# Attention and Winograd-style convolution on one core: head, statistics, gram sum and last rows reordered, outer row differences moved from GpSimd to VectorE

### What is the reference?

```python
def _gn(v, G=32, eps=1e-5):          # mean and variance over the 4 channels of a group and all pixels
    ...
    return ((g - m) / jnp.sqrt(s + eps)).reshape(v.shape)

# layer 0, linear attention on _gn(x)
qkv = einsum('bchw,oc->bohw', x, w_qkv)        # 4 heads of 32
k = softmax(k, axis=-1)                        # over the 16384 pixels
context = einsum('bhdn,bhen->bhde', k, v)
out = einsum('bhde,bhdn->bhen', context, q)
y = einsum('bchw,oc->bohw', out, w_out) + b_out
x = x + y
# layer 1, 3x3 convolution, padding 1
x = x + conv3x3(_gn(x), weight)
```

### Which lines change?

The head now multiplies 8 blocks instead of 11, waits for the identity alone before it transposes, and stages the last three blocks of image 0 in buffers of their own, so that all 16 loads are issued at once; the taps of the convolution are loaded after them. The gram sum of the pixels takes the split form (a high and a low part) in image 0 too, from block 8 on, two blocks at a time. The statistics of the later images are taken one block per step and begin four blocks earlier; their summing up stands at block 12, ahead of that block's gram product. The outer row differences go from GpSimd to VectorE. The last tile of the last image is summed in place and stored in two plain stores instead of a store and an accumulating store. The diff, cut to its core:

```diff
-                     + [("pair", n) for n in range(2)] + [("points", n) for n in range(3)])
+                     + [("pair", n) for n in range(2)] + [("e_block", n) for n in range(2)] + [("et", 0)])
...
-NATIVE_BLOCKS = 0
-
-HEAD_BLOCKS = 11
-FIRST_GROUPS = (tuple(range(HEAD_BLOCKS)),) + tuple((b,) for b in range(HEAD_BLOCKS, BLOCKS))
+HEAD_BLOCKS = 8
+FIRST_GROUPS = (tuple(range(HEAD_BLOCKS)),) + MOMENT_GROUPS[HEAD_BLOCKS // 2:]
...
-        out += [("take_near", t), ("far_rows", t)]
+        out += [("take_near", t)] + ([("far_rows", t)] if t < ALL_TILES - 1 else [])
...
-        out += [("row_end", t), ("edge", t), ("send", t)] if last else []
+        if t == ALL_TILES - 1:
+            out += [("first_rows", t), ("row_end", t), ("edge", t), ("last_row", t)]
+        elif last:
+            out += [("row_end", t), ("edge", t), ("send", t)]
...
+def stat_events(q, b):
+
+    i, j = (q + 1, b + 4) if b < 12 else (q + 2, b - 12)
+    return [("stat", i, j), ("load_stat", BLOCKS * (i - 1) + j + 2)] if i < IMAGES else []
...
+        out += [] if b < HEAD_BLOCKS else [("split", b)]
...
+        out += [("pivot", 2)] if b == 12 else []
+        out += stat_events(0, b) if b > 11 else []
...
+        if b == 12 and q + 1 < IMAGES:
+            out += [("moments", q + 1)]
+            out += [("pivot", q + 2)] if q + 2 < IMAGES else []
         out += [("scale_key", q + 1)] if q + 1 < IMAGES and b == 14 else []
...
-        out += [] if moments_native(q, b) else [("split", s)]
...
-        out += [("add_gram", s)]
+        out += [("add_gram", s), ("split", s)]
...
-        if q + 1 < IMAGES:
-            out += [("pivot", q + 1)] if b == 0 else []
-            for _ in range(0 if b > 11 else 2 if b % 3 == 2 else 1):
-                j = next(pending)
-                out += [("stat", q + 1, j), ("load_stat", BLOCKS * q + j + 2)]
-            out += [("moments", q + 1)] if b == 12 else []
+        out += stat_events(q, b)
...
             for n in range(BLOCKS):
-                if n > 12:
-
-                    sp.wait_ge(first_stats, n - 8)
-                    sp.wait_ge(head_turned, 2 * (n - 8))
                 sp.dma_start(first_place(n), x[0, :, n * BLOCK:(n + 1) * BLOCK]).then_inc(first_signal(n)[0], 16)
+            for n, src in enumerate((w_top, w_middle, w_bottom)):
+                sp.dma_start(taps_of(n), src).then_inc(conv_weights_loaded, 16)
...
+                    elif what in ("first_rows", "last_row"):
+
+                        made = slice(0, 3) if what == "first_rows" else slice(3, 4)
+                        sp.wait_ge(last_rows_made, 1 if what == "first_rows" else 2)
+                        sp.dma_start(rows_of(out, at[0]).rearrange("c (t r w) -> c t r w", r=4, w=WIDTH)[:, :, made],
+                                     stage[:, at[0] % 2, :, made]).then_inc(last_stored, 16)
...
-            pe.wait_ge(weights_loaded, 16 * 8)
+            pe.wait_ge(ident_loaded, 16)
             for n in range(HEAD_BLOCKS):
                 head_turn(n)
                 if n:
                     head_moments(n - 1)
             head_moments(HEAD_BLOCKS - 1)
+            pe.wait_ge(weights_loaded, 16 * 7)
...
-            for dst, src in ((ident, identity), (gmat, group_mean), (mask, head_mask), (wk_raw, w_key), (wv_sb, w_value),
-                             (wq_sb, w_query), (wo_sb, w_out), (b_sb, b_out)):
+            act.dma_start(ident[:, :], identity).then_inc(ident_loaded, 16)
+            for dst, src in ((gmat, group_mean), (b_sb, b_out), (wk_raw, w_key), (mask, head_mask), (wv_sb, w_value),
+                             (wq_sb, w_query), (wo_sb, w_out)):
                 act.dma_start(dst[:, :], src).then_inc(weights_loaded, 16)
-            for n, src in enumerate((w_top, w_middle, w_bottom)):
-                act.dma_start(taps_of(n), src).then_inc(conv_weights_loaded, 16)
...
-                if b >= NATIVE_BLOCKS + 2:
-                    act.wait_ge(cov_done, groups_until(q) + 1 + max(n for n, group in enumerate(MOMENT_GROUPS) if group[-1] < b - 1 or b - 2 in group))
-                else:
-                    act.wait_ge(cov_done, groups_until(q))
+                act.wait_ge(cov_done, groups_until(q) + sum(1 for group in groups_of(q) if group[0] <= b - 2))
...
+            def outer(t):
+                dve.wait_ge(tile_loaded[t % 2], tile_value(t))
+                if t:
+
+                    dve.wait_ge(points_ready, PAIRS * t)
+                above = x_tile[:, t % 2, 0:TILE_ROWS, :].rearrange("c (t r) w -> c r t w", r=4)
+                below = x_tile[:, t % 2, 2:2 + TILE_ROWS, :].rearrange("c (t r) w -> c r t w", r=4)
+                dve.tensor_tensor(diffs[:, 0:4:3], above[:, 0:4:3], below[:, 0:4:3], ALU.subtract).then_inc(outer_ready, 1)
...
+            def first_rows(t):
+                dve.wait_ge(far_summed, t + 1)
+                dve.wait_ge(origin_added, t + 1)
+                dve.tensor_tensor(stage[:, t % 2, :, 0:2], stage[:, t % 2, :, 0:2], far_sum[:, :, 0:2], ALU.add)
+                dve.scalar_tensor_tensor(out=stage[:, t % 2, :, 2], in0=far_sum[:, :, 0], scalar=P2,
+                                         in1=stage[:, t % 2, :, 2], op0=ALU.mult, op1=ALU.add).then_inc(last_rows_made, 1)
+
+            def last_row(t):
+
+                dve.wait_ge(edge_added, t + 1)
+                dve.scalar_tensor_tensor(out=stage[:, t % 2, :, 3], in0=far_sum[:, :, 1], scalar=P2 - 1.0,
+                                         in1=stage[:, t % 2, :, 3], op0=ALU.mult, op1=ALU.add).then_inc(last_rows_made, 1)
...
-            def outer(t):
-                pool.wait_ge(tile_loaded[t % 2], tile_value(t))
-                if t:
-
-                    pool.wait_ge(points_ready, PAIRS * t)
-
-                    pool.wait_ge(near_taken, t)
-                above = x_tile[:, t % 2, 0:TILE_ROWS, :].rearrange("c (t r) w -> c r t w", r=4)
-                below = x_tile[:, t % 2, 2:2 + TILE_ROWS, :].rearrange("c (t r) w -> c r t w", r=4)
-                pool.tensor_tensor(diffs[:, 0:4:3], above[:, 0:4:3], below[:, 0:4:3], ALU.subtract).then_inc(outer_ready, 1)
```

More of the change, by code:

```diff
@@ L65, in groups_until, with in_head @@
     return sum(len(groups_of(i)) for i in range(q))
-def moments_native(q, b):
-    return q == 0 or b < NATIVE_BLOCKS
+def in_head(q, b):
+    return q == 0 and b < HEAD_BLOCKS
 LAST_TILE = ALL_TILES - TILES
@@ L180, in step_events @@
         return first_step_events()
-    pending = iter(range(BLOCKS))
     for b in range(BLOCKS):
@@ L223, in step_events @@
         out.append(("load", s + RING))
-        if q + 1 < IMAGES:
-            out += [("pivot", q + 1)] if b == 0 else []
-            for _ in range(0 if b > 11 else 2 if b % 3 == 2 else 1):
-                j = next(pending)
-                out += [("stat", q + 1, j), ("load_stat", BLOCKS * q + j + 2)]
-            out += [("moments", q + 1)] if b == 12 else []
-    assert next(pending, None) is None or q + 1 == IMAGES
+        out += stat_events(q, b)
     return out
@@ L348, in build @@
         MEANS, GROUP, VAR1, TAP_SUMS, MEAN, VAR = 0, 2, 3, 4, 13, 14
+        ident_loaded = sem("ident_loaded")
         weights_loaded = sem("weights_loaded")
@@ L352, in build @@
         constants_set = sem("constants_set")
-        first_loaded = [sem(f"first_loaded{n}") for n in range(9)]
+        first_loaded = [sem(f"first_loaded{n}") for n in range(BLOCKS - RING)]
         ring_loaded = [sem(f"ring_loaded{n}") for n in range(RING)]
@@ L422, in build @@
         far_stored = sem("far_stored")
+        last_rows_made = sem("last_rows_made")
+        last_stored = sem("last_stored")
         stage_added = [sem(f"stage_added{n}") for n in range(2)]
@@ L441, in splits @@
         def splits(s):
-            q, b = divmod(s, BLOCKS)
-            return (BLOCKS - NATIVE_BLOCKS) * (q - 1) + b - NATIVE_BLOCKS + 1
+            return s - HEAD_BLOCKS + 1
         def moments_before(q, b):
@@ L482, in first_place @@
                 return x_pair[:, m, :]
+            if kind == "e_block":
+                return e_block[:, m, :]
+            if kind == "et":
+                return et.rearrange("c b h s n -> c (b h s n)")[:, 0:BLOCK]
             whole = points.rearrange("c u t w -> c (u t w)") if kind == "points" else x_tile.rearrange("c b r w -> c (b r w)")
@@ L488, in first_signal @@
             kind, m = FIRST_PLACES[n]
-            if kind == "ring":
-                return ring_loaded[m], 16
-            return first_loaded[m + {"points": 0, "tiles": 3, "pair": 7}[kind]], 32 if n > 12 else 16
+            return ring_loaded[m] if kind == "ring" else first_loaded[n - RING], 16
         def tile_value(t):
@@ L554, in _ @@
                         sp.dma_start(rows_of(out, at[0]), far_sum.rearrange("c t r w -> c (t r w)")).then_inc(far_stored, 16)
-            sp.wait_ge(far_stored, 16 * ALL_TILES)
+            sp.wait_ge(far_stored, 16 * (ALL_TILES - 1))
             for n in range(2):
-                sp.wait_ge(stage_added[n], 16 * (ALL_TILES // 2))
```

(41 more changed lines are left out.)

### What did one profiled run look like?

One profiled execution on the slowest core, in us unless ns is written; L12 is line 12 of the kernel. 1 busy time (PEld: TensorE's weight loads), 2 busy tenths in 40 slices (PEclk: granted clock), 3 DMA queues, 4 the chain that ended last, 5 costly groups with the idle time before them and its releaser, 6 DMA issues.

```text
span 1824.0 us, 26765 instructions
## 1 busy us (share of the span) xinstructions
PE 1745.8 (96%) x9720; PEld 1402.8 (77%) x9720; DVE 1451.0 (80%) x2137; ACT 1055.5 (58%) x1751; POOL 247.2 (14%) x158
## 2 busy tenths in 40 slices
PE   6897899999999999999999999999999999999997
PEld 6576688778887788787887778877888788888665
DVE  4573488887988878888788888888798887888896
ACT  2464476556765566655776566665676546554332
POOL 1000001110111101111111111111011111111221
PEclk9899899999999999999999999999999999999999
DMA  6472256664775556766577466666477545555586
GB/s 235 169 240 70 93 186 230 187 185 159 249 234 172 164 192 227 222 188 178 201 234 215 153 198 194 229 198 184 160 249 237 155 139 169 171 161 153 177 237 167
DMA packets 67951, 344.62 MB, mean 189 GB/s; under 512 B 7664, under 2 KB 10992, under 8 KB 43248
## 3 DMA queue, kind: packets, MB, share of 16 engines
q1 hardware_dynamic: 57024, 274.75, 41.1%
q0 software_dynamic: 9216, 67.11, 18.6%
q10 hardware_dynamic: 1584, 1.05, 0.2%
HBM read 207.62 MB, written 134.22 MB: 187 GB/s over the span
## 4 chain that ended last, share of the span: by engine, by line
PE 72%; DVE 15%; issue 5%; ACT 5%; DMA 2%; ACTq 0%; DVEq 0%; POOLq 0%; SPq 0%; POOL 0%
PE conv_ps L562 10%; PE conv_ps L564 10%; PE conv_ps L563 10%; PE wide_ps L624 10%; PE gram_ps L663 9%; PE wide_ps L633 5%; PE gram_ps L694 5%; PE wide_ps L640 5%; DVE win_lo L1188 3%; DMA x_pair<-in_x 1%; PE gram_ps L699 1%; DVE points L1183 1%; DVE e_block L1039 1%; ACT x_parts L852 1%; PE conv_ps L779 1%
## 5 line engine op out<-in xcount | busy, mean ns | idle before, releaser
L562 PE MATMUL conv_ps<-win_hi,wc_hi 128*128 128x512 f32 x1104 | 493.6, 447 | 0.0
L564 PE MATMUL conv_ps<-win_hi,wc_lo 128*128 128x512 f32 x1104 | 441.4, 400 | 0.0
L563 PE MATMUL conv_ps<-win_lo,wc_hi 128*128 128x512 f32 x1104 | 440.6, 399 | 0.0
L839 ACT ACTIVATE xt<-wide_ps 128x512 f32<-128x512 f32 x256 | 152.3, 595 | 425.8 <-PE wide_ps L633 425.0
L663 PEld LDWEIGHTS gram_ps<-xt,et 128*128 128x128 f32 x2048 | 246.5, 191 | 16.0 <-issue 6.1
L870 ACT ACTIVATE win_hi<-points 128x1024 fp32r<-128x1024 f32 x184 | 196.5, 1068 | 105.9 <-DVE points L1183 66.6
L624 PE MATMUL wide_ps<-x_ring,wk_now 128*128 128x512 f32 x512 | 246.6, 605 | 8.9 <-ACT e_block L819 5.0
L1188 DVE TENSOR_TENSOR win_lo<-points,win_hi 128x1024 fp32r<-128x1024 f32 x184 | 253.5, 1378 | 0.8 <-ACT win_hi L870 0.8
L663 PE MATMUL gram_ps<-xt,et 128*128 128x129 f32 x2048 | 250.1, 274 | 3.4 <-issue 1.8
L562 PEld LDWEIGHTS conv_ps<-win_hi,wc_hi 128*128 128x128 f32 x1104 | 208.7, 189 | 57.1 <-issue 20.6
L1055 DVE TENSOR_TENSOR x_parts<-xt,x_parts 128x1024 fp32r<-128x1024 f32 x112 | 137.2, 1225 | 144.4 <-ACT x_parts L852 144.4
(11 more groups left out here) (169 smaller groups left out, 2288.6 us busy)
## 6 DMA issues: line engine op xcount, KB each, us to landing
x_ring<-in_x SPq DMA_DIRECT2D x128, 512.0 KB, 8.0
out<-far_sum SPq DMA_DIRECT2D x64, 1024.0 KB, 5.6
out<-stage POOLq DMA_DIRECT2D x64, 1024.0 KB, 11.8
x_pair<-in_x SPq DMA_DIRECT2D x114, 512.0 KB, 6.3
x_tile<-in_x SPq DMA_DIRECT2D x48, 1152.0 KB, 5.3
x_tile<-in_x SPq DMA_DIRECT2D x16, 1088.0 KB, 4.9
points<-in_x SPq DMA_DIRECT2D x6, 512.0 KB, 5.8
x_tile<-in_x SPq DMA_DIRECT2D x4, 512.0 KB, 12.5
```

Source lines behind the costliest of these rows:

```text
L562: pe.matmul(ps_out, w_hi, m_hi, start=start, stop=False)
L563: pe.matmul(ps_out, w_hi, m_lo, start=False, stop=False)
L564: return pe.matmul(ps_out, w_lo, m_hi, start=False, stop=stop)
L839: act.activation(xt[:, s % 2, SUB * h:SUB * (h + 1), 1:GRAM], xt_ps.rearrange("n (s c) -> n s c", c=CH), ACT.Identity).then_inc(xt_ready, 1)
```

### What were the times without the change?

| what | value |
|---|---|
| time, median of 3 runs | 1819.21 us (1816.3 to 1820.24) |
| the profiled execution's own time | 1825.79 us |
| span of the profiled execution | 1824.0 us |
| TensorE matmul (PE) busy | 1745.8 us, 96% |
| VectorE (DVE) busy | 1451.0 us, 80% |
| ScalarE (ACT) busy | 1055.5 us, 58% |
| GpSimd (POOL) busy | 247.2 us, 14% |

### Faster or slower?

Run time went down by 2.8%.

The changed kernel takes 1768.69 us (median of 4 runs, 1766.27 to 1770.51), the kernel before 1819.72 us in the same comparison: a ratio of 0.9722, 95% interval 0.9705 to 0.9739. The profiled execution took 1770.51 us, with a span of 1768.7 us.

The account below looks back on a forecast made before the run. TensorE, busy 96% of the span, was taken as the bound, with time won only where it stands still or works less. Terms -16 -2 -2 -9 +3 -3 sum to -29, so 1790 us, 8 times in 10 between 1779 and 1803.

Parts of the forecast that it names:

- 9 us for the later images: Later images: TensorE's weight loads wait 13.8 us in six places for the moments; earlier, spread statistics give 9 us back.
- Outer differences, "nothing net": Tile pipeline: outer differences cost VectorE 78 us, mostly regained as near points are no longer slowed by GpSimd; nothing net.
- the case that the prediction put at 1868 us: Tile pipeline: VectorE's slowdown is not GpSimd's doing, all 78 us are added, 1868 us; chance of slower 0.05.
- Image 0, 3 us lost: Image 0: eight splits of 1.2 us on VectorE, mostly hidden, cost 3 us more.
- Head, -16 and -2: Start: earlier transposes of eight blocks save 16 us; key scaling without a GpSimd subtraction beside it saves 2 us.
- Key products, -2: After the head: key products (3.78 us for one before) start after a shorter pause, saving 2 us.
- End, -3: Last store: a plain store of a quarter of the rows, after one more addition, replaces the accumulating store, saving 3 us.

### Why the prediction missed

The main cause of the measured outcome is that in the seven later images TensorE hardly pauses any more and keeps its full granted clock: the stretch of seven images takes 1451.8 us where it took 1494.1, 42.3 us of the 55.3 us by which the span shrank. TensorE stands still for 2.6 us of that stretch where it stood for 24.4, which is 21.8 us; and 3.4 us of it are at the lower level of the granted clock (1.2 of 2.4 GHz) where 30.7 were, which is worth about 14 us. For the other 7 us no run isolates a cause.

- **The failed step: 9 us for the later images.** The prediction counted there one wait alone, that for the moments (the summed-up statistics of the next image), and set everything else at nothing. That wait stopped TensorE for 8.9 us before and is gone, so the 9 us were right for it. Measured for the seven images: 42.3 us. Three parts of the change share it, and put back one at a time in the changed kernel they cost, over the seven images, 18.7 us (the places of statistics, pivot and moments in the list of events), 17.6 us (the split, the making of the pixels' low part, behind the reciprocal root and the addition to the gram sum) and 7.7 us (the outer differences off GpSimd): 44.0 us in sum. The prediction had no term for TensorE's waits for the gram addition (6.1 us), for ScalarE's evictions, its copies out of the accumulators that TensorE fills again (4.9), and for the one-column `square_mean` (2.7). Nor had it one for ScalarE's wait for the pivot, the value that the statistics are shifted by: with the old places put back, an eviction stood behind it in ScalarE's list, and TensorE stood 1.0 us an image for that.
- **A drop of the clock was not in the sum.** With the split alone put back ahead of the root and the gram addition, TensorE's pause there is only 0.34 us an image, yet the time from image to image grows by 2.2 us (209.7 to 211.9): behind the pause and a run of one-column products (the tap sums) the granted clock is 0.89 over 2.8 us and 0.65 over the next 4 us. In the kernel before it is 0.84 and 0.69 at the same place, in the changed kernel 1.00 and 1.00.
- **Outer differences, "nothing net".** Half right: VectorE's busy time did not grow (one addition of the near points, 128x512, fell from 1086 to 683 ns, as estimated), so the 78 us did not fall into the tile pipeline, the case that the prediction put at 1868 us. But with the outer differences alone put back on GpSimd the kernel took 1777.50 us, 7.9 us more. An operation that TensorE waits for, on a single column, took 1407 ns on average beside GpSimd and 220 ns without; that wait is 2.5 us in all, and the rest of the 7.9 us was not traced. The Trainium skill, page "SBUF — State Buffer", section "Who interferes with whom", says that a VectorE instruction with two inputs in SBUF contends with a GpSimd instruction that reads SBUF; these traces agree, with 1086 and 683 ns for the same near points.
- **Image 0, 3 us lost.** Mis-sized: its blocks took 19.5 us more (112.8 to 132.3). With the plain gram sum of image 0 alone put back they took 116.7 us and the kernel 1753.67 us, 15.9 us less than the changed kernel's 1769.56, so most of it is the split form of the gram sum. It isn't only the 1.2 us of each split, which the prediction priced: VectorE stands up to 5.0 us ahead of one until ScalarE has made the high part, with the next running maximum behind it in its list. The Trainium skill, page "PSUM — Partial Sum Buffer", section "Engine vs sequencer instructions", calls the queues of ScalarE and VectorE strict FIFO; the trace agrees, the maximum starting at 96.09 us behind a split that waited until 91.44.
- **Head, -16 and -2, right in size.** TensorE started at 5.10 us (7 was assumed), the first statistics product came at 29.92 (31 was assumed), 17.3 us earlier, and the way from it to the first key product shrank from 4.8 to 2.8 us, as the key scaling in it fell from 2.36 to 0.28 us. The reason given for that scaling, a GpSimd subtraction beside it, is only one way to it: with the outer differences alone put back on GpSimd the scaling still took 0.29 us, as the subtraction then began at 33.99 us, behind it.
- **Key products, -2, not in this execution.** From the first key product to the third it took 12.5 us before (52.05 to 64.57) and after (32.73 to 45.19). In another execution of the changed kernel it took 10.8 us (32.27 to 43.08), so the term stays open.
- **The fold of image 0 (its attention turned into one matrix) was not in the sum.** It got 10.8 us shorter (35.4 to 24.6). With the split put back ahead of the root it takes 32.2 us, 7.6 more, and with the old places of the statistics 28.6 us, 4.0 more.
- **End, -3.** Measured -4.5 from the last landmark (the last scaling of an attention matrix) to the end. From the end of TensorE's last product to the end of the span it is 10.4 us before and 5.5 us after; no run isolates it.

Two errors of opposite sign partly hid each other: the gain in the later images was put 33 us too low, and the loss in image 0 16 us too low. The first was the larger.

### What carries over to other kernels?

Where one engine is busy 96%, price every pause of it, not only the longest line of the waits list: here seven images with 24 us of pauses and about 15 us lost to the lower clock had 42 us to give. On engines that work through a list in order, an operation's place can cost more than its duration: put what another engine waits for (root, gram addition, running maximum) ahead of what waits itself (a split, a pivot), and look at the whole list behind every wait. A form that does no harm where the loop has other work to overlap (the split in images 1 to 7, beside which TensorE hardly pauses) may be dear in the stretch that has none (image 0).

### What did the runs show of the hardware?

A pause of 0.34 us ahead of 2.1 us of one-column products, with TensorE busy 2.77 of 2.80 us by the records, was followed by a granted clock of 0.65 over the next 4 us; without the pause the same products were followed by 1.00. Pauses of 1.0 and 1.5 us elsewhere in an image, with the old places of the statistics, were followed by no such drop in the middle of the run. The kernel before, with the same pause ahead of the same products, shows 0.84 and then 0.69. A VectorE operation on one column took 1407 ns on average in a kernel whose GpSimd subtracts beside it, and 220 ns in one whose GpSimd doesn't; one that overlapped a subtraction ended 0.02 us after it (602.93 and 602.91 us).
